# A limit of four indirect DMAs in flight, with a semaphore per sub-tile, in a two-layer graph network kernel

## The chip, the cores and the metric

The kernel runs on one core of a Trainium2 chip. The metric is the device time of one execution in microseconds (us); of several runs the median is taken. Within the core five instruction queues run beside each other: TensorE (PE; its weight loads are shown as PEld), VectorE (DVE), ScalarE (ACT), GpSimd (POOL) and SyncE (SP). SP issues the plain DMAs, GpSimd the indirect ones, which gather or scatter 128 rows by a list of row numbers. Queues meet only at semaphores: a DMA adds 16 to its semaphore when it has landed, an engine's instruction adds 1.

## What is computed

Two message-passing layers over a graph of N = 6250 nodes and E = 100000 edges, sorted by their target `dst`; features are 128 wide. Cut to what matters:

```python
# layer 0: x[row] is gathered through src, x[col] through dst
radial   = gaussian_smearing(edge_weight)                       # 50 values for each edge
h        = silu(concat([x[src], x[dst], radial]) @ Wm1 + bm1)
messages = silu(h @ Wm2 + bm2) @ Wm3 + bm3
out      = segment_sum(messages, dst)
u        = silu(concat([x, out]) @ Wu1 + bu1) @ Wu2 + bu2
x        = layernorm(x + silu(u @ Wi1 + bi1) @ Wi2 + bi2)
# layer 1: attention on edge_attr_128, sums by src and by dst
xt       = logmap0(x)
att      = sigmoid(concat([xt[src], xt[dst], edge_attr]) @ att_w.T + att_b)
support  = xt + segment_sum(xt[src] * att, src) + mean_by(src, edge_attr) + mean_by(dst, edge_attr)
x        = layernorm(x + proj(expmap0(support)))
```

## The kernel before

The edges are cut into M = 196 chunks of 512, each of four sub-tiles of 128 edges (n = 0 to 3). Each engine has its own program, written out by hand, and waits on counted semaphores; a helper (`Eng`) leaves a wait out if the engine has already waited for as much.

**Layer 0** (about 76 to 1290 us of the span) runs in ticks. GpSimd gathers the source rows of chunk i out of the DRAM table `ptab` with four indirect DMAs, one for each sub-tile (`layer_pool`, L1060), into one of NGP = 6 buffers `gp`, which the profile calls `ra`. It may start on chunk i when TensorE has counted up `h1p` for chunk i - 6, at the end of L1324. In the tick of chunk i + 3 TensorE transposes the four sub-tiles into PSUM (L1320, where `v` is the weight and `ident` the moving operand) and adds the product with the radial and target part (L1324). Before the change all four gathers of a chunk count up one semaphore, `gp0` to `gp5` by the buffer, and TensorE waits once, for 64 more, ahead of the first transpose. SP loads beside it, in each tick, a window of `qtab` and of `reld`, and in some ticks the distances and the fill of a DRAM table `gtab` with a pattern (36 writes of 688 KB each in the first half).

**Layer 1** begins before layer 0 has ended. SP loads the 512 rows of `edge_attr_128` of chunk i into one of NE = 8 buffers `row` (`row_load`, L896; `ring` in the profile). ACT completes the rows (L944, L952) and counts up `lb`. GpSimd then scatters them into `gtab` with four indirect DMAs (`rows_pool`, L933). `row_load` of chunk i waits until the scatters of chunk i - 8 have landed; before the change those are counted on `sc0` to `sc7` by the buffer. When all chunks of one of five groups are scattered (`slots_done`), SP loads `gtab` back in units (L1414) and TensorE adds them up (L1651). GpSimd has no other work than these 784 gathers and then 784 scatters, and issues them in this order.

The change touches `row_load`, `slots_done`, `rows_pool`, `layer_pool` and `layer_pe`, and the lists of semaphores. All lines here and in the rows are those of the kernel before.

Of the kernel before, what the change touches and what calls it, by code (L numbers as in the profile page):

```python
# [17 lines left out]
NE, NGP, NOD = 8, 6, 4  # L18
NRD, NVAL, NQW = 6, 3, 4
NWN, NO2, NPR = 4, 4, 2  # L20
# [7 lines left out]
FILL = 4  # L28
NCST = 264
STAGE = 9400  # L30

# [122 lines left out]
class Region:  # L154
# [4 lines left out]
    def take(self, shape, dt, words):  # L159
# [7 lines left out]
        if len(shape) == 3:  # L167
# [6 lines left out]
       "acc0", "lim") + tuple(f"pt{i}" for i in range(6))  # L174
LAYER = (tuple(f"rb{i}" for i in range(3)) + tuple(f"qw{i}" for i in range(NQW)) + tuple(f"gp{i}" for i in range(NGP))
         + tuple(f"wb{i}" for i in range(4))
# [3 lines left out]
         "abt", "abc", "abw")  # L180
ROWS = (tuple(f"ea{i}" for i in range(NE)) + tuple(f"sc{i}" for i in range(NE)) + tuple(f"wn{i}" for i in range(NWN))
        + ("odr", "bwp", "dm", "lb", "rp", "acce", "zacc"))
# [7 lines left out]
def gnn_kernel(nc, A, out):  # L190
# [10 lines left out]
    with ctx:  # L201
# [16 lines left out]
        s = {n: ctx.enter_context(nc.semaphore(n)) for n in PRO + LAYER + NODES + ROWS + REST}  # L218
# [20 lines left out]
        gis = sb("gis", [P, 4, M], i32)  # L239
# [651 lines left out]
        def row_load(e, i):  # L891
            e0 = edge0(i)
            if i >= NE:
                e.wait_ge(s[f"sc{i % NE}"], 64 * (i // NE))
                e.wait_ge(s["rp"], i - NE + 1)
            SP.dma_start(row[i % NE][:, :, 0:H], A["edge_attr_128"][e0:e0 + ME, :].rearrange(  # L896
                "(s p) f -> p s f", p=P)).then_inc(s[f"ea{i % NE}"], 16)
# [17 lines left out]
        def slots_done(e, i):  # L915

            for j in range(NE):
                if i >= j:
                    e.wait_ge(s[f"sc{j}"], 64 * ((i - j) // NE + 1))

        def rows_sp(e, r):
            if 0 <= r + 3 < M:
                row_load(e, r + 3)
            if 0 <= r + 3 < C1:
                window_load(e, r + 3)

        def rows_pool(e, i):
            e.wait_ge(s["idx"], i + 1)
            e.wait_ge(s["idxe"], 4)
            e.wait_ge(s["zf"], 16 * len(FILLS))  # L930
            e.wait_ge(s["lb"], i + 1)
            for n in range(4):
                G.indirect_dma_start(  # L933
                    out=gtab[group_of(i)][:, :], out_offset=bass.IndirectOffsetOnAxis(ap=idx[:, n, i:i + 1], axis=0),
                    in_=row[i % NE][:, n, :], in_offset=None).then_inc(s[f"sc{i % NE}"], 16)

# [111 lines left out]
        def layer_pool(e):  # L1048
            e.wait_ge(s["tp"], 13 * 16)
            e.wait_ge(s["r2"], 3)  # L1050
            e.wait_ge(s["b3"], 48)
            e.wait_ge(s["rb"], 1)
            e.wait_ge(s["c1"], 5)
            e.wait_ge(s["r3"], 5)
            for t in TICKS:
                i = chunk(t, 0)
                if i is not None:
                    e.wait_ge(s["h1p"], i + 1 - NGP)
                    for n in range(4):
                        G.indirect_dma_start(  # L1060
                            out=gp[i % NGP][:, n, :], out_offset=None, in_=ptab[:, :],
                            in_offset=bass.IndirectOffsetOnAxis(ap=gis[:, n, i:i + 1], axis=0)).then_inc(s[f"gp{i % NGP}"], 16)
            for i in range(RE):
                rows_pool(e, i)
# [209 lines left out]
        def layer_pe(e):  # L1274
            settled(e)
            for t in TICKS:
# [38 lines left out]
                if i is not None:  # L1315
                    v, bk = gp[i % NGP], banks[(1, 5)[i % 2]]
                    e.wait_ge(s["h1"], i - 1)
                    e.wait_ge(s[f"gp{i % NGP}"], 64 * (i // NGP + 1))
                    for n in range(4):
                        T.matmul(bk[:, n * P:(n + 1) * P], v[:, n, :], ident, start=(n == 0), stop=False, is_transpose=True,  # L1320
                                 skip_group_check=True)
# [790 lines left out]
```

## Time and profile before

| what | value |
|---|---|
| time, median of 3 runs | 2708.51 us (2707.11 to 2714.91) |
| profiled execution, span | 2669.9 us |
| TensorE busy, matmuls | 1766.1 us, 66% |
| VectorE busy | 1679.0 us, 63% |
| ScalarE busy | 1361.0 us, 51% |
| GpSimd busy | 1498.9 us, 56%, 1572 instructions |
| TensorE's granted clock, mean | 0.761 of full speed |

The profile gives no time of its own for the profiled execution beyond its span; the median of the runs is 38.6 us longer than that span. A share of busy time is a mean over stages: TensorE was busy 78% of each 200 us between 400 and 1000 us and 34% between 1400 and 1600 us.

### The profile page before, as it was taken

The numbers are of one execution on the slowest core, as the hardware profiler recorded it, in microseconds if no ns is written. First come the engines' busy times: TensorE is split into PE (matmuls) and PEld (weight loads), VectorE is DVE, ScalarE is ACT, GpSimd is POOL, SyncE is SP. The second block draws the span as 40 slices with busy tenths as digits, with TensorE's granted clock in tenths as the row PEclk, the third lists the DMA queues.
The fourth block names the chain that finished last, engine by engine and source line by source line (L and its number), as shares of the span: only waits on it lengthen the run. The fifth ranks groups of instructions, "written<-read, shape, count | busy, mean of one in ns | idle before, by whom it ended". The sixth has DMA issues, their size and how long they took to land.

```text
span 2669.9 us, 41647 instructions
## 1 busy us (share of the span) xinstructions
PE 1766.1 (66%) x11127; PEld 1530.4 (57%) x11127; DVE 1679.0 (63%) x5490; ACT 1361.0 (51%) x3965; POOL 1498.9 (56%) x1572
## 2 busy tenths in 40 slices
PE   5677777777878787776643244777775666576770
PEld 5466665655666666565533233677665656576660
DVE  5666666666666677776535334788765555466668
ACT  3666665665666666875425333666643233233224
POOL 3566666665666666655566665566555455555510
PEclk8788888898888778997755556677777677777795
DMA  7465655654333233333433335566555455455541
GB/s 192 122 148 124 150 131 130 148 133 111 88 84 86 84 86 85 87 83 103 133 89 100 87 105 140 160 187 186 171 155 151 147 154 152 142 168 167 172 136 49
DMA packets 337140, 341.98 MB, mean 128 GB/s; under 512 B 67402, under 2 KB 266948, under 8 KB 336898
## 3 DMA queue, kind: packets, MB, share of 16 engines
q1 hardware_dynamic: 283474, 233.47, 33.7%
q0 software_dynamic: 50176, 104.07, 13.2%
q10 hardware_dynamic: 3248, 1.71, 0.3%
q8 instruction: 93, 1.52, 0.2%
q14 instruction: 149, 1.22, 0.1%
HBM read 246.14 MB, written 90.15 MB: 126 GB/s over the span
## 4 chain that ended last, share of the span: by engine, by line
PE 30%; DVE 20%; issue 17%; another core or an unknown queue 15%; ACT 11%; DVEq 3%; SPq 0%; DMA 0%; ACTq 0%
PE bank L1651 8%; PE bank L1010 5%; PE bank L1630 4%; PE bank L1311 3%; DVEq L758 3%; PE bank L1284 3%; PE bank L1324 3%; DVE rt L987 2%; ACT L1093 2%; ACT L779 2%; ACT ring L1093 1%; PE bank L1320 1%; DVE ring L1184 1%; DVE ring L978 1%
## 5 line engine op out<-in xcount | busy, mean ns | idle before, releaser
L933 POOL DMA_INDIRECT gtab<-ring,idx x784 | 753.9, 962 | 556.3 <-ACT ring L952 238.9
L1060 POOL DMA_INDIRECT ra<-ptab,gis x784 | 744.9, 950 | 491.6 <-issue 199.7
L1010 PE MATMUL bank<-ring 128*128 128x78 f32 x1568 | 299.9, 341 | 284.0 <-issue 220.9
L949 ACT ACTIVATE rt<-rt 128x254 f32<-128x254 f32 x536 | 215.4, 403 | 470.7 <-DVE rt L989 347.6
L1010 PEld LDWEIGHTS bank<-ring 128*128 128x128 f32 x1568 | 278.0, 258 | 306.6 <-issue 251.0
L1284 PEld LDWEIGHTS bank<-ring 128*128 128x128 f32 x1568 | 232.9, 215 | 175.9 <-issue 153.8
L1073 ACT ACTIVATE ring<-bank 128x512 f32<-128x512 f32 x196 | 116.3, 594 | 395.3 <-remote 349.0
L1284 PE MATMUL bank<-ring 128*128 128x78 f32 x1568 | 238.1, 293 | 103.4 <-issue 86.4
L1651 PE MATMUL bank<-ring 128*128 128x130 f32 x1312 | 230.7, 332 | 86.5 <-issue 67.2
L1630 PE MATMUL bank<-rt 128*128 128x126 f32 x1072 | 196.6, 328 | 108.0 <-issue 73.8
L1311 PEld LDWEIGHTS bank<-wm,ring 128*128 128x128 f32 x1568 | 250.7, 228 | 25.5 <-issue 10.9
L1651 PEld LDWEIGHTS bank<-ring 128*128 128x128 f32 x1312 | 207.0, 238 | 100.5 <-issue 79.8
L1311 PE MATMUL bank<-wm,ring 128*128 128x128 f32 x1568 | 256.7, 316 | 11.5 <-issue 7.6
L1630 PEld LDWEIGHTS bank<-rt 128*128 128x128 f32 x1072 | 175.9, 240 | 114.1 <-issue 113.9
L1169 DVE TENSOR_TENSOR ra<-ra,bank 128x78 f32 x196 | 46.4, 237 | 234.3 <-issue 107.4
L1559 DVE TENSOR_TENSOR ra<-ra,bank 128x130 f32<-128x130 f32 (+2 forms) x140 | 47.4, 339 | 198.8 <-remote 156.4
L1324 PE MATMUL bank<-ra,ring 128*128 128x512 f32 x264 | 164.2, 709 | 7.5 <-issue 5.1
L944 ACT ACTIVATE ring<-ring 128x206 f32<-128x206 f32 x248 | 90.2, 366 | 149.2 <-issue 81.2
L1320 PE MATMUL bank<-cst,ra 128*128 128x128 f32 x784 | 147.7, 316 | 17.5 <-issue 17.3
L987 DVE SCALAR_TENSOR_TENSOR rt<-cst,rt,bank 128x125 f32<-128x125 f32 x536 | 147.7, 339 | 0.0
L1093 ACT ACTIVATE ring<-bank,bcol 128x512 f32<-128x512 f32 x196 | 134.6, 687 | 19.1 <-remote 15.1
L970 DVE TENSOR_TENSOR ra<-ra,bank 128x78 f32 x196 | 45.7, 233 | 152.4 <-remote 79.7
(274 smaller groups left out, 3817.3 us busy)
## 6 DMA issues: line engine op xcount, KB each, us to landing
ring<-in_edge_attr SPq DMA_DIRECT2D x196, 256.0 KB
ring<-gtab SPq DMA_DIRECT2D x89, 393.0 KB
gtab<-ring SPq DMA_DIRECT2D x36, 687.8 KB
ra<-in_edge_weight SPq DMA_DIRECT2D x132, 128.0 KB
ring<-gtab SPq DMA_DIRECT2D x49, 327.5 KB
ring<-reld SPq DMA_DIRECT2D x196, 78.0 KB
ring<-gtab SPq DMA_DIRECT2D x49, 262.0 KB
ra<-ptab,gis POOLq DMA_INDIRECT x784
```

The source lines that it names most:

```text
L933: G.indirect_dma_start(out=gtab[group_of(i)][:, :], out_offset=bass.IndirectOffsetOnAxis(ap=idx[:, n, i:i + 1], axis=0), in_=row[i % NE][: ...
L949: k = S.activation(prl[i % NPR][:, n, :], prl[i % NPR][:, n, :], ACT.Identity, accum_out=lgs[i % 2][:, n:n + 1])
L987: V.scalar_tensor_tensor(out=v[:, n, H:H + NM], in0=iota[:, 0:NM], scalar=srcm[:, n, i:i + 1], in1=bk[:, n, 0:NM], op0=ALU.is_equal, op1=A ...
L1010: k = T.matmul(bk[:, 256:256 + W], row[i % NE][:, n, 0:H], od2[i % NO2][:, n, :], start=(first and n == 0), stop=(n == 3), skip_group_chec ...
L1060: G.indirect_dma_start(out=gp[i % NGP][:, n, :], out_offset=None, in_=ptab[:, :], in_offset=bass.IndirectOffsetOnAxis(ap=gis[:, n, i:i + 1 ...
L1093: S.activation(h1[i % 2], banks[(1, 5)[i % 2]][:, :], ACT.Silu, bias=bcol[:, 3:4]).then_inc(s["h1"], 1)
L1284: k = T.matmul(small_bank(t)[:, 0:W], val[i % NVAL][:, n, :], ohd[i % NOD][:, n, :], start=(n == 0), stop=(n == 3), skip_group_check=True)
L1311: k = T.matmul(bk[:, n * P:(n + 1) * P], h1[i % 2][:, n * P:(n + 1) * P], wm2[:, :], start=False, stop=True, skip_group_check=True)
L1320: T.matmul(bk[:, n * P:(n + 1) * P], v[:, n, :], ident, start=(n == 0), stop=False, is_transpose=True, skip_group_check=True)
L1324: T.matmul(bk[:, :], qw[i % NQW], rad[i % NRD], start=False, stop=True, skip_group_check=True).then_inc(s["h1p"], 1)
L1630: k = T.matmul(banks[(1, 2)[i % 2]][:, n * P:n * P + NM + 1], lkf[i % 2][:, n * P:(n + 1) * P], tw[i % NLK][:, 0:NM + 1], start=(n == 0), ...
L1651: k = T.matmul(bk[:, j * (H + 2):(j + 1) * (H + 2)], coh1[(u - 4) % NCO][:, j * nk + n, :], ct[(u - 4) % NCT][:, j * nk + n, 0:H + 2], sta ...
```

## The change

Gathers and scatters are counted by sub-tile instead of by buffer: `gp0` to `gp3` and `sc0` to `sc3`, each 16 higher for each chunk. Ahead of its DMA number k (k = 4i + n, gathers and scatters counted apart) GpSimd now waits until DMA k - 4 has landed (`landed`, with FLY = 4). TensorE waits ahead of each of its four transposes for the gather of that sub-tile. `row_load` and the load of a group's first unit wait for the four semaphores of sub-tiles through `slots_done`.

```diff
+FLY = 4
             if i >= NE:
-                e.wait_ge(s[f"sc{i % NE}"], 64 * (i // NE))
+                slots_done(e, i - NE)
                 e.wait_ge(s["rp"], i - NE + 1)
...
         def slots_done(e, i):
 
-            for j in range(NE):
-                if i >= j:
-                    e.wait_ge(s[f"sc{j}"], 64 * ((i - j) // NE + 1))
+            for n in range(4):
+                e.wait_ge(s[f"sc{n}"], 16 * (i + 1))
...
+        def landed(e, name, k):
+
+            if k >= 0:
+                e.wait_ge(s[f"{name}{k % 4}"], 16 * (k // 4 + 1))
...
             for n in range(4):
+                landed(e, "sc", 4 * i + n - FLY)
                 G.indirect_dma_start(
                     out=gtab[group_of(i)][:, :], out_offset=bass.IndirectOffsetOnAxis(ap=idx[:, n, i:i + 1], axis=0),
-                    in_=row[i % NE][:, n, :], in_offset=None).then_inc(s[f"sc{i % NE}"], 16)
+                    in_=row[i % NE][:, n, :], in_offset=None).then_inc(s[f"sc{n}"], 16)
...
                     for n in range(4):
+                        landed(e, "gp", 4 * i + n - FLY)
                         G.indirect_dma_start(
                             out=gp[i % NGP][:, n, :], out_offset=None, in_=ptab[:, :],
-                            in_offset=bass.IndirectOffsetOnAxis(ap=gis[:, n, i:i + 1], axis=0)).then_inc(s[f"gp{i % NGP}"], 16)
+                            in_offset=bass.IndirectOffsetOnAxis(ap=gis[:, n, i:i + 1], axis=0)).then_inc(s[f"gp{n}"], 16)
...
                     e.wait_ge(s["h1"], i - 1)
-                    e.wait_ge(s[f"gp{i % NGP}"], 64 * (i // NGP + 1))
                     for n in range(4):
+                        e.wait_ge(s[f"gp{n}"], 16 * (i + 1))
                         T.matmul(bk[:, n * P:(n + 1) * P], v[:, n, :], ident, start=(n == 0), stop=False, is_transpose=True,
                                  skip_group_check=True)
```

GpSimd's queue where the gathers end and the scatters begin, before (semaphores in brackets are those that an instruction waits for; a row without brackets waits for none):

```order
L1060 DMA ra<-ptab,gis 128x128 [waits h1p]
L1060 DMA ra<-ptab,gis 128x128 x3
L933 DMA gtab0<-ring,idx 51456x131 [waits zf,lb,idxe,idx]
L933 DMA gtab0<-ring,idx 51456x131 x3
L933 DMA gtab0<-ring,idx 51456x131 [waits lb,idx]
```

and now:

```order
L1067 DMA ra<-ptab,gis 128x128 [waits gp0,h1p]
L1067 DMA ra<-ptab,gis 128x128 [waits gp1]
L1067 DMA ra<-ptab,gis 128x128 [waits gp2]
L1067 DMA ra<-ptab,gis 128x128 [waits gp3]
L939 DMA gtab0<-ring,idx 51456x131 [waits zf,lb,idxe,idx]
L939 DMA gtab0<-ring,idx 51456x131 x3
L939 DMA gtab0<-ring,idx 51456x131 [waits sc0,lb,idx]
L939 DMA gtab0<-ring,idx 51456x131 [waits sc1]
L939 DMA gtab0<-ring,idx 51456x131 [waits sc2]
L939 DMA gtab0<-ring,idx 51456x131 [waits sc3]
```

No DMA has moved; each of them, but for the first four gathers and the first four scatters, now waits for the one four places ahead of it.

TensorE's queue in one tick of layer 0, before:

```order
L1311 MATMUL bank2<-wm2,ring 128x128 [waits h1]
L1311 MATMUL bank2<-wm2,ring 128x128 x3
L1320 MATMUL bank1<-cst,ra 128x128 [waits gp0]
L1320 MATMUL bank1<-cst,ra 128x128 x3
L1324 MATMUL bank1<-ra,ring 128x512 [waits qw0,otd]
```

and now:

```order
L1318 MATMUL bank2<-wm2,ring 128x128 [waits h1]
L1318 MATMUL bank2<-wm2,ring 128x128 x3
L1327 MATMUL bank1<-cst,ra 128x128 [waits gp0]
L1327 MATMUL bank1<-cst,ra 128x128 [waits gp1]
L1327 MATMUL bank1<-cst,ra 128x128 [waits gp2]
L1327 MATMUL bank1<-cst,ra 128x128 [waits gp3]
L1331 MATMUL bank1<-ra,ring 128x512 [waits qw0,otd]
```

The order is the same; three transposes of a chunk carry a wait that they did not have.

SP's queue around a row load of layer 1, before:

```order
L1428 DMA rt<-bval 78x1
L896 DMA ring<-in_edge_attr_128 128x4x128 [waits rp,sc5]
L758 TENSOR_LOAD baser [waits h1p]
L758 ISA x2
L1428 DMA rt<-srcq 50x512
```

and now:

```order
L1435 DMA rt<-bval 78x1
L897 DMA ring<-in_edge_attr_128 128x4x128 [waits sc3,sc2,rp,sc1,sc0]
L759 TENSOR_LOAD baser [waits h1p]
L759 ISA x2
L1435 DMA rt<-srcq 50x512
```

A row load waits for five semaphores where it waited for two. In the two built programs, counted over the way that this input takes, instructions that only wait number 186 more on SP's queue, 190 more on GpSimd's and as many as before on TensorE's: there the new waits ride on the transposes themselves.

## Rows read from the trace of the kernel before

**Rows 1.** The profile's page: its span, and by engine the chain that ended last.
```profile
span 2669.9 us, 41647 instructions
...
PE 30%; DVE 20%; issue 17%; another core or an unknown queue 15%; ACT 11%; DVEq 3%; SPq 0%; DMA 0%; ACTq 0%
```

**Rows 2.** The page's groups of GpSimd: busy, mean ns | idle before, main releaser.
```profile
L933 POOL DMA_INDIRECT gtab<-ring,idx x784 | 753.9, 962 | 556.3 <-ACT ring L952 238.9
L1060 POOL DMA_INDIRECT ra<-ptab,gis x784 | 744.9, 950 | 491.6 <-issue 199.7
```

**Rows 3.** Line L1060 alone: GpSimd's longest waits with a named releaser, us and times.
```profile
  PE bank L1324: 85.1, 35
```

**Rows 4.** GpSimd's gathers by time: start, duration, idle before; chunk borders at 225.49 and 230.48.
```profile
225.49 0.94 POOL L1060 DMA_INDIRECT ra<-ptab,gis  x1 [2.19 <-remote]
226.74 0.94 POOL L1060 DMA_INDIRECT ra<-ptab,gis  x1 [0.30 <-issue]
...
229.23 0.95 POOL L1060 DMA_INDIRECT ra<-ptab,gis  x1 [0.30 <-issue]
230.48 0.94 POOL L1060 DMA_INDIRECT ra<-ptab,gis  x1 [0.30 <-issue]
231.73 0.94 POOL L1060 DMA_INDIRECT ra<-ptab,gis  x1 [0.30 <-issue]
```

**Rows 5.** DMA queue of GpSimd, packets and MB: the page's total over the span.
```profile
q0 software_dynamic: 50176, 104.07, 13.2%
```

**Rows 6.** The same queue in windows from 225.49 to 230.48, 234.23 and 235.1.
```profile
q0 software_dynamic: 36, 0.07, 5.7%
...
q0 software_dynamic: 55, 0.11, 4.7%
...
q0 software_dynamic: 76, 0.17, 6.1%
```

**Rows 7.** GpSimd's scatters by time: end of a run of 24, and the next.
```profile
1528.52 0.95 POOL L933 DMA_INDIRECT gtab<-ring,idx  x1 [0.30 <-issue]
1537.96 0.95 POOL L933 DMA_INDIRECT gtab<-ring,idx  x1 [8.48 <-ACT ring L944]
```

**Rows 8.** GpSimd's DMA queue in windows 1528.5 to 1530.6 and 1528.5 to 1532.
```profile
q0 software_dynamic: 64, 0.13, 19.5%
...
q0 software_dynamic: 64, 0.13, 11.7%
```

**Rows 9.** Landing of a direct DMA: count, KB each, median us from issue.
```profile
ptab<-ring SPq DMA_DIRECT2D x12, 256.0 KB, 2.5
```

**Rows 10.** Instructions of L1060 alone in two windows, with counts.
```profile
0.00:470.50 470.50, 269.80 (x284) 0.83 0.59 143
...
100.00:600.00 500.00, 314.78 (x333) 0.86 0.58 137
```

**Rows 11.** Instructions of L1320 alone up to 494.85 us: matmuls, then weight loads.
```profile
0.00:494.85 494.85, 55.43 (x281) 44.84 (x282) 0.83 0.59 143
```

**Rows 12.** L933 alone, 1600 to 2400 us.
```profile
1600.00:2400.00 800.00, 447.14 (x466) 0.72 0.56 159
```

**Rows 13.** TensorE's weight loads by time: L1297 and L1311 carry a met wait.
```profile
880.21 0.10 PEld L1297 LDWEIGHTS bank<-ring,ltb 128*128 128x128 bf16 x1
880.24 0.10 PEld L1299 LDWEIGHTS bank<-ring,onesb 128*128 128x128 bf16 x1
880.26 0.10 PEld L1307 LDWEIGHTS bank<-bm2r,onesb 128*128 128x128 bf16 x1
880.29 1.07 PEld L1311 LDWEIGHTS bank<-wm,ring 128*128 128x128 f32 x8
```

**Rows 14.** SP's own waits, 1600 to 2400 us: total, times, longest.
```profile
SPq L758 <- remote: 173.5, 34, 11.5
```

**Rows 15.** SP's queue by time where it issues slowly: start, duration.
```profile
1646.55 0.70 SPq L1414 DMA_DIRECT2D ring<-gtab  x1
```

**Rows 16.** GpSimd by time: the last scatter of all.
```profile
2546.14 0.96 POOL L933 DMA_INDIRECT gtab<-ring,idx  x1 [0.30 <-issue]
```

More of the change, by code:

```diff
@@ L174 @@
        "acc0", "lim") + tuple(f"pt{i}" for i in range(6))
-LAYER = (tuple(f"rb{i}" for i in range(3)) + tuple(f"qw{i}" for i in range(NQW)) + tuple(f"gp{i}" for i in range(NGP))
+LAYER = (tuple(f"rb{i}" for i in range(3)) + tuple(f"qw{i}" for i in range(NQW)) + tuple(f"gp{i}" for i in range(4))
          + tuple(f"wb{i}" for i in range(4))
@@ L180 @@
          "abt", "abc", "abw")
-ROWS = (tuple(f"ea{i}" for i in range(NE)) + tuple(f"sc{i}" for i in range(NE)) + tuple(f"wn{i}" for i in range(NWN))
+ROWS = (tuple(f"ea{i}" for i in range(NE)) + tuple(f"sc{i}" for i in range(4)) + tuple(f"wn{i}" for i in range(NWN))
         + ("odr", "bwp", "dm", "lb", "rp", "acce", "zacc"))
```

## The prediction

> **What bounds the kernel now.** I read the chain that ended last first, to see which queues are on it: TensorE, VectorE and ScalarE, with stalls of unknown origin; GpSimd is not named at all and SP stands at 0% [rows 1]. Then GpSimd's groups: 784 gathers and 784 scatters, each about 0.95 us long, with 492 and 556 us of idle time before them [rows 2]. In layer 0 this idle time is for the most part a wait for TensorE, which frees a buffer at the end of L1324 [rows 3]; in layer 1 the largest part ends with ScalarE, which completes the rows [rows 2]. So GpSimd follows the other engines in both stages. Its rate says the same: 333 gathers in 500 us are 1.50 us each, 6.0 us for a chunk [rows 10], and 466 scatters in 800 us are 1.72 us each, 6.9 us for a chunk [rows 12], while GpSimd left alone starts one every 1.25 us [rows 4], 5.0 us for a chunk.
>
> **The limit of four.** What matters is how long an indirect DMA takes from its start on GpSimd to its landing, against the 5.0 us after which GpSimd comes to the fourth one behind it. The profile gives no landing time for indirect DMAs, but it counts the packets of GpSimd's queue: 50176 for 1568 DMAs, 32 each [rows 5]. The typical case: a scatter starts at 1528.52 us and GpSimd then rests [rows 7]. From 1528.5 to 1530.6 us the queue starts 64 packets, those of this scatter and of the one before, and up to 1532 us not one more [rows 8]. So it took 2.1 us. I counted all 1568 in this way, taking packets in the order of their starts. The median is 2.6 us, 95% take under 4.9 us, and the longest is 8.2 us.
>
> The longest shows what the change does at its worst. A gather starts at 226.74 us [rows 4]. From 225.49 to 230.48 us there are 36 packets, the 32 of the gather ahead and 4 of this one; at 234.23 us there are 55, still short of 64, and at 235.1 us there are 76 [rows 6]. It landed at 235.0 us. The gather four places behind it started at 231.73 us [rows 4] and would now be held for 3.3 us. Over all DMAs, 36 of 1568 started before the one four places ahead had landed, the first at 111.3 us and the last at 2518.0 us, 32 of them between 100 and 600 us, where the table is filled. The sum is **21 us of holding**, on GpSimd alone. The semaphore's way and GpSimd's restart come on top, and these packets don't show them. With 0.76 us added to each landing and the holds carried forward the sum is 40 us, and no gather starts more than 4 us late; with 2 us added it is 185 us, and the worst gather is 22 us late. I take the 40 us. The only nearby row with a semaphore's time in it is a direct DMA of 256 KB, landed 2.5 us after its issue [rows 9], which leaves no room for 2 us of semaphore alone.
>
> **Who waits for GpSimd in layer 0.** TensorE's transposes, behind which L1324 and everything after it in TensorE's queue stand. The cover is the ring of six buffers. GpSimd has started 284 gathers by 470.50 us [rows 10], the last of chunk 70 among them. TensorE comes to the first transpose of that chunk, the 281st, just before 494.85 us [rows 11]: 24 us later. Less the longest landing, 8.2 us, 16 us remain; worked out for each of the 196 chunks from its own landing, this chunk has the least, 19.4 us. A shift of 4 us is hidden. If the cover were gone, 21 to 40 us would be added. For the same reason **the finer wait gains nothing**: a transpose can't start earlier on a gather that has long landed.
>
> **TensorE's added waits.** 588 more (196 times three), none an instruction of its own. The trace has the same form: L1297's and L1311's first weight load carry a wait that is met. L1297 to L1299 is 0.03 us, L1299 to L1307, where none waits, 0.02 us, and L1307 to L1311 0.03 us [rows 13]. So a met wait costs 0 to 0.01 us, all of them 0 to 6 us. I take 0, since the rows' last digit is all that differs. A gain is excluded: nothing is taken from TensorE.
>
> **GpSimd's added waits.** 190 instructions that only wait, and waits riding on nearly all DMAs. At 230.48 us a chunk begins, with a wait for `h1p` that was met: its distance from the gather before is 1.25 us, as it is to the next, which has no wait [rows 4]. So 0 to 0.01 us each. Even 0.30 us each, the whole gap between two DMAs [rows 4], would be 1.2 us in a chunk, hidden in layer 0 by the 1.0 us that GpSimd idles for each chunk (6.0 less 5.0) and by the 16 us.
>
> **Layer 1.** Four of the 36 holds are here, 1.2 us in sum. Behind a held scatter stand only later scatters. Who waits for these: SP's row load of eight chunks on, which comes three chunks early, so five chunks or 34 us later, and the first unit of a group. The last scatter of all starts at 2546.14 us [rows 16], with the one four places ahead landed 3 us before, so it isn't held. SP has 186 more waiting instructions on 188 row loads. Behind them stand the windows, lookups and units. A slow slot on SP is 0.70 us long [rows 15], so the price lies between 0 and 0.70 times 186 = 130 us of SP's queue. SP idles 173.5 us in 800 us in one of its waits alone [rows 14], 1.5 us for each of 117 chunks, and loads rows and windows three chunks ahead. I take 0 for the path.
>
> **The sum.** 0 (holds, hidden) + 0 to 6 us (TensorE) + 0 (SP, hidden) on a span of 2669.9 us [rows 1]. The 38.6 us outside the span stay, so the median of 2708.5 us stays: **2709 us**. About 0.3%, or 8 us, is what a measurement of this kernel can tell from no change; the three runs lie 7.8 us apart.
>
> **Rivals.** *One, slower: the semaphore comes late.* Held DMAs are released by the semaphore, not by the data. If it came 4 us after the packets that I counted, a gather would take some 7.0 us in the fill stage instead of 3.0 us and set the pace there: 1.0 us above TensorE's 6.0 us, for 84 chunks less the 19 us of cover, +65 us; with 3 us it would be about +10 us. It decides from about 2 us of delay, where the cover is used up. I price it in between, +30 us: 2739 us. For it speaks that 76 gathers in 100 to 600 us have less than 1 us to spare; against it the direct DMA's 2.5 us [rows 9]. The Trainium skill ("Perfetto Trace Analysis", section on the HWDGE DMA instruction) says that the last descriptor, which counts up the semaphore, waits until the write before it is confirmed, and that this can take surprisingly long where the target is HBM. That speaks against the scatters above all; by it layer 1 would be the stage that slows. In this trace the two scatters' packets have all started within 2.1 us [rows 8], with nothing behind them, so a long delay isn't seen.
>
> *Two, slower: SP is late.* Between 1237 and 1644 us there are 54 row loads that wait; at 0.70 us each, with SP's windows last for VectorE, that is +38 us, 2747 us. It decides where SP loses its three chunks of lead. For it: SP's slow slots. Against: SP is at 0% of the chain [rows 1] and idles [rows 14].
>
> *Three, faster: gentler bursts.* While gathers are held, SP's loads share the DMA engines with fewer of them. Each of the 32 holds in the fill stage might free a third of a microsecond for a load that TensorE waits for: -10 us, 2699 us. Against: the bursts are the same in the 98% of cases where nothing is held.
>
> *That the change does not do what it says* is nearly the forecast itself: in 1532 of 1568 cases the limit isn't reached.
>
> There is a second rule of the Trainium skill against the change ("SBUF — State Buffer", "SBUF: two separate sides"): a VectorE copy can keep GpSimd from writing descriptors, and a DMA of 620 ns took 3100 ns. By it an indirect DMA would take 2.5 us longer now and then, 5.1 us instead of 2.6 us, just at the limit, with a hold of 0.1 us each time; the trace has gathers of 0.95 us with little spread [rows 2, 4], so this isn't seen.
>
> **How the numbers follow.** No measurable change 0.78; rival one 0.07, rival two 0.07, rival three 0.08. The forecast's own range is 2701 to 2717 us, from 8 us to either side. Those three tails hold 0.22; I widen a little into the slower ones, to 2700 and 2720 us. Faster by over 0.3%: 0.08; within: 0.78; slower: 0.14.
>
> **What would show it.** GpSimd's first gather of a chunk is still released by TensorE's L1324 in most chunks, holds by a DMA stand between 100 and 600 us and sum to 20 to 60 us; L1320 has no wait for a DMA; the four transposes still follow each other without a gap; 284 gathers are started by about 470 us. It is wrong if GpSimd's idle time before L1060 grows by more than 100 us, if TensorE waits at L1320, or if the chunk's pace between 1237 and 2400 us changes by more than 0.05 us.

## The result and the profile after

The changed kernel takes **2721.79 us** (median of 20 runs, 2694.86 to 2746.58) against 2707.52 us (20 runs, 2686.55 to 2726.97) for the kernel before. The ratio is **1.0052, 95% interval 1.0030 to 1.0075**: slower by about 14 us, a little outside the predicted range of 2700 to 2720 us and on the side to which the forecast gave 0.14.

The page of the changed kernel, with its span and the chain that ended last by engine (it answers [rows 1]), the groups of GpSimd (as [rows 2]; the scatters are now L939, the gathers L1067) and of the transposes, now L1327:

```profile
span 2725.2 us, 41925 instructions
...
PE 27%; issue 19%; DVE 17%; another core or an unknown queue 14%; ACT 8%; DMA 6%; POOL 3%; DVEq 3%; SPq 0%; ACTq 0%; POOLq 0%
...
L939 POOL DMA_INDIRECT gtab<-ring,idx x784 | 754.7, 963 | 562.9 <-issue 492.1
L1067 POOL DMA_INDIRECT ra<-ptab,gis x784 | 746.2, 952 | 532.0 <-issue 209.6
...
L1327 PE MATMUL bank<-cst,ra 128*128 128x128 f32 x784 | 149.2, 308 | 65.8 <-issue 39.7
```

GpSimd and its DMAs, absent before, are 9% of the chain. I call it a hold where the limit keeps GpSimd from starting a gather, and the lead the time from the landing of a chunk's last gather to TensorE's first transpose of that chunk. What GpSimd waits for ahead of the gathers and what TensorE waits for at its transposes, up to the end of layer 0 (us in total, times, longest; compare [rows 3]):

```profile
POOL ra L1067 <- DMA ra<-ptab,gis: 103.0, 46, 5.6
```

```profile
PE bank L1327 <- DMA ra<-ptab,gis: 25.8, 18, 5.0
```

So 46 gathers are held by a DMA, for 103 us, where I had worked out 40 us. By 470.50 us 271 gathers are started where [rows 10] has 284 (281 in the control that follows):

```profile
0.00:470.50 470.50, 258.38 (x271) 0.83 0.56 139
```

One hold, as the chain of waits has it (start, length, what):

```profile
164.75 7.21 DMA ra<-ptab,gis
171.96 0.02 issue
171.98 0.02 POOLq L151
172.00 0.70 issue
172.70 0.94 POOL ra L1067
```

The gather that starts at 164.75 us lands 7.21 us later, and the one four places behind starts 0.74 us after that. While the fills run, such a hold comes about every second tick, as the fills do.

For the experiments I use one mark: the start of the first scatter, at which GpSimd has done all gathers. It is 1247.4 us in a second profile of the kernel before (span 2709.6 us, below called the control), and 1278.9 us after the change. Each of the other kernels has one profile. In five of them in which no gather is held (the control, the scatters' half and its repeat, eight in flight, SP's waits) the mark lies between 1247.0 and 1249.1 us, but on the page of before at 1237.3 us. So a difference of ten microseconds between two kernels says little, one of twenty or thirty does.

```profile
1247.39 0.99 POOL L933 DMA_INDIRECT gtab<-ring,idx  x1 [0.30 <-issue]
```

```profile
1278.92 0.99 POOL L939 DMA_INDIRECT gtab<-ring,idx  x1 [0.30 <-issue]
```

The spans differ by 15.6 us at the end (2709.6 and 2725.2): layer 0 loses 32 us, what follows gives some back.

### The profile page after: what moved, and what is told of

The parts are those of the page before. It is cut to its first block, busy times and chain, and to the rows that moved or that the text cites. A ratio compares the mean times of both kernels' runs of the same rounds, so it can differ in the third digit from the quotient of the medians.

```text
span 2725.2 us, 41925 instructions
## 1 busy us (share of the span) xinstructions
PE 1745.2 (64%) x11029; PEld 1499.7 (55%) x11127; DVE 1677.0 (62%) x5490; ACT 1362.6 (50%) x3965; POOL 1501.1 (55%) x1572
## 3 DMA queue, kind: packets, MB, share of 16 engines
q14 instruction: 152, 1.25, 0.2%
## 4 chain that ended last, share of the span: by engine, by line
PE 27%; issue 19%; DVE 17%; another core or an unknown queue 14%; ACT 8%; DMA 6%; POOL 3%; DVEq 3%; SPq 0%; ACTq 0%; POOLq 0%
DMA ra<-ptab,gis 6%; PE bank L1658 5%; PE bank L1016 5%; PE bank L1318 4%; PE bank L1331 3%; PE bank L1291 3%; DVE rt L993 3%; POOL ra L1067 3%; DVEq L759 2%; PE bank L1637 2%; PE bank L1327 2%; DVE ring L984 1%; DVE rt L987 1%; DVE ring L1541 1%
## 5 line engine op out<-in xcount | busy, mean ns | idle before, releaser
L939 POOL DMA_INDIRECT gtab<-ring,idx x784 | 754.7, 963 | 562.9 <-issue 492.1
L1067 POOL DMA_INDIRECT ra<-ptab,gis x784 | 746.2, 952 | 532.0 <-issue 209.6
L1016 PEld LDWEIGHTS bank<-ring 128*128 128x128 f32 x1568 | 277.8, 257 | 325.3 <-issue 263.4
L1291 PEld LDWEIGHTS bank<-ring 128*128 128x128 f32 x1568 | 227.6, 213 | 149.5 <-issue 105.5
L1318 PEld LDWEIGHTS bank<-wm,ring 128*128 128x128 f32 x1568 | 241.9, 218 | 94.9 <-issue 82.8
L1658 PE MATMUL bank<-ring 128*128 128x130 f32 x1312 | 222.0, 323 | 79.7 <-issue 40.5
L1658 PEld LDWEIGHTS bank<-ring 128*128 128x128 f32 x1312 | 199.0, 231 | 89.9 <-issue 48.7
L1327 PE MATMUL bank<-cst,ra 128*128 128x128 f32 x784 | 149.2, 308 | 65.8 <-issue 39.7
L1176 DVE TENSOR_TENSOR ra<-ra,bank 128x78 f32 x196 | 46.4, 237 | 231.0 <-issue 141.9
L1331 PE MATMUL bank<-ra,ring 128*128 128x512 f32 x264 | 156.6, 679 | 7.5 <-issue 6.0
L1327 PEld LDWEIGHTS bank<-cst,ra 128*128 128x128 f32 x784 | 110.7, 162 | 76.6 <-issue 49.2
```

The source lines that it names most:

```text
L939: G.indirect_dma_start(out=gtab[group_of(i)][:, :], out_offset=bass.IndirectOffsetOnAxis(ap=idx[:, n, i:i + 1], axis=0), in_=row[i % NE][: ...
L1016: k = T.matmul(bk[:, 256:256 + W], row[i % NE][:, n, 0:H], od2[i % NO2][:, n, :], start=(first and n == 0), stop=(n == 3), skip_group_chec ...
L1067: G.indirect_dma_start(out=gp[i % NGP][:, n, :], out_offset=None, in_=ptab[:, :], in_offset=bass.IndirectOffsetOnAxis(ap=gis[:, n, i:i + 1 ...
L1291: k = T.matmul(small_bank(t)[:, 0:W], val[i % NVAL][:, n, :], ohd[i % NOD][:, n, :], start=(n == 0), stop=(n == 3), skip_group_check=True)
L1318: k = T.matmul(bk[:, n * P:(n + 1) * P], h1[i % 2][:, n * P:(n + 1) * P], wm2[:, :], start=False, stop=True, skip_group_check=True)
L1331: T.matmul(bk[:, :], qw[i % NQW], rad[i % NRD], start=False, stop=True, skip_group_check=True).then_inc(s["h1p"], 1)
```

## Experiments

Three theories to begin with. **First:** the limit holds gathers until the lead over TensorE is used up, and TensorE then waits for gathers. **Second:** the scatters' limit or SP's waits. **Third:** the added waits themselves, on TensorE and GpSimd.

**Control: the kernel before once more**, unchanged.

> The kernel before, once more, as a control: its profile before came from an execution whose span, 2669.9 us, is shorter than any of the 20 timed runs (2686.6 to 2727.0 us), so a second profile is needed to compare stages. All theories: the same time, ratio 1.000 within its interval, span 2690 to 2725 us; gathers' cover at TensorE's first transpose 15 us or more in every chunk, no wait of TensorE for a gather.

Measured 0.9989 (0.9958 to 1.0021).

**Each half alone.** The gathers' half has the changes in `layer_pool` and `layer_pe` only, the scatters' half those in `rows_pool`, `row_load` and `slots_done` only.

```diff
+                        landed(e, "gp", 4 * i + n - FLY)
...
+                landed(e, "sc", 4 * i + n - FLY)
```

> The gathers' half of the change alone: limit of four and semaphores by sub-tile for the gathers, waits of the transposes; scatters, row loads and unit loads as before. Theory 1 (the limit holds gathers in the fill stage until the cover of 19 us is eaten, and TensorE then waits for gathers): all of the loss, +14 us, ratio 1.003 to 1.0075; TensorE waits 15 to 40 us at the transposes for gathers, between 100 and 600 us. Theory 2 (the scatters' limit and SP's 186 added waits cost it in layer 1): 0, ratio 1.000.

> The scatters' half alone: limit of four and semaphores by sub-tile for the scatters, row loads and unit loads wait for four semaphores; gathers and TensorE as before. Theory 1: 0, ratio 1.000 within its interval, no wait of TensorE for a gather. Theory 2: all of the loss, +14 us.

Measured: the gathers' half **1.0088 (1.0054 to 1.0122)**, first scatter at 1269.7 us, 64.8 us of holds; the scatters' half **0.9962 (0.9938 to 0.9986)**, first scatter at 1247.7 us. Together that is +0.50%, the whole change is +0.52%. The loss is the gathers' limit. The second theory falls, and SP's waits cost nothing that shows.

**Eight gathers in flight** instead of four, on eight semaphores, all waits kept.

```diff
-FLY = 4
+FLY, GFLY = 4, 8
...
-                        landed(e, "gp", 4 * i + n - FLY)
+                        landed(e, "gp", 4 * i + n - GFLY, GFLY)
```

> The change with eight gathers in flight instead of four, on eight semaphores; the same number of waits on GpSimd and TensorE, scatters as in the change. Theory 1: a gather lands, semaphore and restart included, 3 to 9.5 us after its start, under the 10 us after which the eighth behind it comes, so next to nothing is held: ratio 1.000, no wait of TensorE for a gather. Theory 3 (the added waits on TensorE and GpSimd cost it, not the limit): +14 us as in the change.

Measured 0.9981 (0.9949 to 1.0013), first scatter at 1249.1 us. As many waits, but no holds and no loss: the third theory falls for GpSimd.

**Two gathers in flight.**

```diff
+FLY, GFLY = 4, 2
```

> The change with two gathers in flight instead of four (scatters stay at four). GpSimd is then held at nearly every gather, so the pace of layer 0 gives directly how long landing and restart take together: a chunk takes twice that time. With the 0.76 us that the prediction added to a landing of 2.6 us a chunk takes 6.7 us, 0.5 us above the 6.2 us of before, and the kernel some 100 us longer. With the 2.2 us that the profile of the changed kernel suggests it takes 9.6 us, and the kernel is 600 to 700 us longer. TensorE would wait for gathers throughout layer 0. If the limit costs nothing and only the added waits do (third theory), the kernel stays within 1% of the changed one.

Measured 2936.57 us in a single run, 237 us above the kernel before, nearer to the first figure than to the second. The chain shows why:

```profile
312.17 2.38 DMA ra<-ptab,gis
314.55 0.33 issue
314.88 0.94 POOL ra L1067
...
317.02 2.33 DMA ra<-ptab,gis
319.35 0.49 issue
319.85 6.90 DMA ra<-ptab,gis
```

A landing takes 2.3 to 2.4 us as a rule and now and then 6.9 us; GpSimd starts 0.3 to 0.5 us later. The restart is cheap; what the prediction had too small are the long landings.

**Waiting once** ahead of the first transpose, for all four sub-tiles, beside the gathers' half.

```diff
                     for n in range(4):
                         e.wait_ge(s[f"gp{n}"], 16 * (i + 1))
+                    for n in range(4):
                         T.matmul(bk[:, n * P:(n + 1) * P], v[:, n, :], ident, start=(n == 0), stop=False, is_transpose=True,
```

> The gathers' half of the change, with TensorE waiting for all four sub-tiles ahead of the first transpose, as before, instead of for one ahead of each. First theory (the held gathers cost it): the same as the gathers' half, ratio 1.006 to 1.012, perhaps 1 to 2 parts in a thousand more since no transpose can start on an early sub-tile. Third theory (the waits on the transposes cost it): back to 1.000.

Measured 1.0090 (1.0060 to 1.0120), as the gathers' half: TensorE's finer waits neither cost nor bring anything. The third theory is out.

**Fills spread**, in the changed kernel and, as a control, in the kernel before.

```diff
-                if 8 <= t < 8 + 2 * len(FILLS) and t % 2 == 0:
-                    q, b0, b1, r0, r1 = FILLS[(t - 8) // 2]
+                if 8 <= t < 8 + 4 * len(FILLS) and t % 4 == 0:
+                    q, b0, b1, r0, r1 = FILLS[(t - 8) // 4]
```

> The changed kernel, with the fills of the DRAM table issued in every fourth tick instead of every second: the same 36 writes, spread over twice the time. First theory (the limit holds gathers for some 1.3 us per chunk while the fills run, more than the 1.0 us that GpSimd idles per chunk, until the lead is used up): with half as many fills per chunk the holds fall to about 0.6 us per chunk, GpSimd's idle time takes them, the lead stays above 10 us, and the ratio to the kernel before is 0.995 to 1.001. Third theory (the added waits cost it): it stays at 1.005. If each fill costs the same hold and these can't be made up between, the lead is used up later and the ratio is about 1.004.

> The kernel before with the table fills in every fourth tick instead of every second, no limit: the control for the spread fills under the limit, which kept the gathers' lead at 20 us throughout and was still 0.54% slower. If spreading the fills is what cost that, this kernel has a ratio of 1.004 to 1.007 and layer 0 ends some 30 us later than in the kernel before. If the limit costs time in a way that doesn't go through the lead, the ratio is 0.998 to 1.002.

Measured: with the limit **1.0054 (1.0019 to 1.0088)**, without it 1.0000 (0.9978 to 1.0022). This is where my first theory failed. Worked out as in the prediction, no chunk's gathers land less than 19.5 us ahead of its first transpose (for the gather read below that count is 2 us too kind), and TensorE's waits for them, in all of layer 0, are

```profile
PE bank L1327 <- DMA ra<-ptab,gis: 5.5, 5, 1.2
```

and yet the first scatter comes at 1277.2 us, against 1252.5 us in its control. GpSimd was held for 79.4 us in 41 times. The holds cost time although TensorE has its data.

**A ring of 14 gather buffers** up to chunk 139 (eight of them in the rows' buffers, idle until layer 1), limit of four.

```diff
+    return i % (NGP + NE) if i < LONG else i % NGP
...
+        gp += [r[:, :, 0:H] for r in row]
```

> The change with a ring of 14 gather buffers instead of 6 up to chunk 139: eight more lie in the rows' buffers, which layer 1 uses later. The limit of four and all waits stay. First theory (the holds use up the lead, and only then TensorE waits): the holds stay at 50 to 80 us, but the lead starts at some 60 us and is not used up, TensorE's transposes wait under 5 us for a DMA, and the ratio is 0.996 to 1.001. If the held gathers or the waits cost time in another way, it stays at 1.005 although TensorE has no wait for a gather.

Measured **1.0140 (1.0108 to 1.0172)**, first scatter at 1298.7 us. With a lead of over 36 us up to chunk 139, TensorE waits 5.0 us for gathers, in 5 times:

```profile
PE bank L1342 <- DMA ra<-ptab,gis: 4.6, 4, 1.7
...
PE bank L1342 <- DMA ring<-ptab,gis: 0.4, 1, 0.4
```

So the loss does not need a used-up lead, and the first theory falls as its explanation. In the change itself the lead was used up as well: TensorE waits there 18 times for gathers, 25.8 us. But this kernel also fills its longer ring in one run of gathers while TensorE starts, so it needed a control: **the long ring with eight in flight**, where nothing is held.

> The control for the long ring: 14 gather buffers up to chunk 139, eight gathers in flight, so that nothing is held, with GpSimd free to run ahead. New theory: TensorE's instructions come slowly (one in some 0.7 us, with no wait on record) while GpSimd issues more than about eight gathers in a row without a pause; a hold costs nothing by itself, but the run of gathers that makes up for it afterwards does. By it this kernel loses some 30 us in the first 14 chunks, where GpSimd fills the longer ring in one run beside TensorE's first ticks (ratio 1.005 to 1.012), and nothing later. If the holds themselves cost the time, the ratio is 0.998 to 1.002.

Measured 1.0070 (1.0040 to 1.0101), first scatter at 1269.9 us. TensorE comes to chunk 14 at 196 us instead of 159 us, and there the loss is made. The holds of the limit, 87.0 us, cost 1298.7 less 1269.9, 29 us, on top.

**Runs of 16 gathers:** the same kernel, with GpSimd starting only when the buffers of four chunks are free.

```diff
+                    if i < LONG and i % 4 == 0:
+                        e.wait_ge(s["h1p"], user_before(i + 3) + 1)
```

> The same with GpSimd waiting, ahead of every fourth chunk up to 139, until the buffers of four chunks are free: it then issues 16 gathers in a row, 20 us, and pauses 4 us; nothing is held by a DMA and the lead stays above 30 us. New theory (long runs of gathers slow TensorE): TensorE's idle time without a recorded wait grows from 220 us in layer 0 to well over 250 us, and the ratio is 1.01 to 1.04. If only holds cost time, or only a lead that is used up, it is the same as the long ring without the groups of four, within 0.3%.

Measured **1.0896 (1.0847 to 1.0945)**, more than twice what I thought possible, with nothing held and a lead of over 70 us from chunk 14 to 139. Here it can be seen how TensorE runs while GpSimd issues gathers, and after. GpSimd by time, the end of one run and the start of the next:

```profile
308.54 0.94 POOL L1084 DMA_INDIRECT ring<-ptab,gis  x1 [0.31 <-issue]
309.79 0.95 POOL L1084 DMA_INDIRECT ring<-ptab,gis  x1 [0.30 <-issue]
321.64 0.95 POOL L1084 DMA_INDIRECT ring<-ptab,gis  x1 [10.91 <-PE bank L1348]
```

TensorE in the same stretch (start, time, line, tile, count, idle time before):

```profile
305.75 0.19 PE L1318 MATMUL bank<-ring 128*128 128x49 bf16 x1
306.82 0.18 PE L1318 MATMUL bank<-ring 128*128 128x49 bf16 x1 [0.89 <-issue]
308.92 0.18 PE L1318 MATMUL bank<-ring 128*128 128x49 bf16 x1 [1.92 <-issue]
311.79 0.20 PE L1318 MATMUL bank<-ring 128*128 128x49 bf16 x1 [2.68 <-issue]
313.87 0.20 PE L1321 MATMUL bank<-ring,ltb 128*128 128x49 bf16 x1 [1.89 <-issue]
...
317.80 1.01 PE L1308 MATMUL bank<-ring 128*128 128x78 f32 x8
...
321.20 1.01 PE L1308 MATMUL bank<-ring 128*128 128x78 f32 x8
```

The two halves of it, each with busy time and instructions of TensorE, its weight loads, VectorE, ScalarE and GpSimd:

```profile
306.80:313.90 7.10, 0.59 (x4) 0.32 (x4) 0.93 (x3) 0.00 (x0) 3.02 (x4) 0.73 0.57 129
313.90:321.60 7.70, 7.48 (x49) 6.63 (x50) 6.18 (x22) 7.42 (x11) 0.00 (x0) 0.80 0.27 83
```

At the end of the run TensorE issues 4 matmuls in 7.1 us, one to three microseconds apart, and "issue" says that it waits for nothing on record. Soon after GpSimd has stopped it issues 49 in 7.7 us and a chunk takes 3.4 us. The granted clock, 0.73 and 0.80, doesn't explain a factor of ten.

The control shows the same in small. GpSimd issues eight gathers, the last at 412.47 us, and pauses; TensorE crawls from 411 to 414.8 us and is then quick again:

```profile
412.47 0.95 POOL L1060 DMA_INDIRECT ra<-ptab,gis  x1 [0.30 <-issue]
415.32 0.95 POOL L1060 DMA_INDIRECT ra<-ptab,gis  x1 [1.90 <-remote]
```

```profile
411.95 0.18 PE L1294 MATMUL bank<-ring 128*128 128x49 bf16 x1 [0.51 <-issue]
413.39 0.20 PE L1294 MATMUL bank<-ring 128*128 128x49 bf16 x1 [1.25 <-issue]
414.80 0.24 PE L1294 MATMUL bank<-ring 128*128 128x49 bf16 x2 [1.21 <-issue]
414.87 0.22 PE L1297 MATMUL bank<-ring,ltb 128*128 128x49 bf16 x1
```

In the changed kernel, such a crawl lasts from 202 to 226 us; GpSimd, behind a hold that ended at 193.67 us, issues 23 gathers with gaps of at most 0.5 us, until 222 us:

```profile
206.61 0.37 PE L1318 MATMUL bank<-wm,ring 128*128 128x128 f32 x1 [1.87 <-issue]
208.73 0.37 PE L1318 MATMUL bank<-wm,ring 128*128 128x128 f32 x1 [1.74 <-issue]
210.84 0.37 PE L1318 MATMUL bank<-wm,ring 128*128 128x128 f32 x1 [1.74 <-issue]
```

**Shorter runs in the kernel before.** Could the interference be used the other way? GpSimd zeroes a small tile of its own ahead of each chunk and waits for it, once or twice (PAUSE is 1 or 2); or, in a third kernel, the third gather of a chunk waits for TensorE's second products (`h2p`).

```diff
+                    for _ in range(PAUSE):
+                        G.memset(idle[:, :], 0.0).then_inc(s["idle"], 1)
+                        e.wait_ge(s["idle"], PAUSE * i + _ + 1)
```

```diff
+                        if n == 2:
+                            e.wait_ge(s["h2p"], i - 6)
```

> The kernel before, where GpSimd writes zeros to a small tile of its own ahead of each chunk's gathers and waits for that write: a pause of perhaps 0.3 to 0.5 us after every four gathers. Without it GpSimd issues eight in a row in the steady state. If TensorE is slowed by runs of more than about six gathers, a pause that breaks them gives TensorE its rate back, and GpSimd's own pace of 5.3 to 5.5 us a chunk becomes the limit: up to 0.5 us a chunk or 100 us less in layer 0, a ratio of 0.96 to 0.99. If a pause this short breaks nothing, or GpSimd's share of the time counts and not the length of the run, the ratio is 0.997 to 1.003.

> The same with two such writes and waits in a row: a pause of some 0.7 to 1 us a chunk, so 5.7 to 6.0 us for GpSimd's chunk. If a break of the run helps and needs more than one write, this one shows it, with a ratio of 0.97 to 0.995. If only the number of gathers counts, it is 0.997 to 1.01, the upper end where GpSimd's chunk comes to over 6.0 us.

> The kernel before, where the third gather of each chunk waits until TensorE is through its second group of products in the tick after the one that freed the buffer. That paces GpSimd by TensorE in halves of a chunk without a fixed pause. If shorter runs help TensorE, the ratio is 0.97 to 0.995; if TensorE passes both points so quickly that the wait is always met, it is 0.998 to 1.002.

Measured 1.0007 (0.9977 to 1.0037), **1.0109 (1.0074 to 1.0145)** and 0.9996 (0.9960 to 1.0032). None is a gain. The pauses are shorter than I had thought, since the write lies in the gap of 0.30 us between two gathers: with two of them the border of a chunk goes from 1.25 to 1.61 us,

```profile
301.68 0.96 POOL L1065 DMA_INDIRECT ra<-ptab,gis  x1 [0.30 <-issue]
302.63 0.39 POOL L1062 MEMSET idle<- 128x64 f32 x2
303.29 0.95 POOL L1065 DMA_INDIRECT ra<-ptab,gis  x1 [0.27 <-issue]
```

0.36 us more, 70 us in 196 chunks; and the first scatter comes at 1273.1 us, 26 us late, although every run is broken after four gathers. So it isn't only the length of a run: a delay of GpSimd of a third of a microsecond a chunk is paid for too.

**Holds by hand.** That left one question, whether the limit matters at all or only the delay. The kernel before, no limit, seven such writes (PAUSE is 7) ahead of every second chunk up to chunk 96.

```diff
+                    for j in range(PAUSE if i % 2 == 0 and i < 98 else 0):
+                        G.memset(idle[:, :], 0.0).then_inc(s["idle"], 1)
+                        e.wait_ge(s["idle"], PAUSE * (i // 2) + j + 1)
```

> The kernel before, no limit and no new wait on a DMA, in which GpSimd writes zeros to a small tile of its own seven times, each waited for, ahead of the gathers of every second chunk up to chunk 96: some 2.1 us of delay 49 times, 103 us in all, about what the changed kernel's gathers are held for while the fills run, and as often. If a delay of GpSimd costs layer 0 a third of its length, whatever causes it and although TensorE has gathers in hand, the first scatter starts 30 to 40 us later than in the kernel before (1247 us) and the ratio is 1.005 to 1.015. If the cost is in the limit itself (its semaphores, or the gathers' place among the other transfers), or if GpSimd's 1.0 us of idle time a chunk takes the delay, the ratio is 0.998 to 1.003.

Measured **1.0089 (1.0055 to 1.0122)**, first scatter at 1268.7 us. One delay, between two chunks, is 299.37 less 296.73 less the usual 1.25, 1.39 us:

```profile
296.73 0.95 POOL L1065 DMA_INDIRECT ra<-ptab,gis  x1 [0.30 <-issue]
297.68 1.42 POOL L1062 MEMSET idle<- 128x64 f32 x7
299.37 0.95 POOL L1065 DMA_INDIRECT ra<-ptab,gis  x1 [0.27 <-issue]
```

Most are of this size, a few are 1.63 us; 49 times 1.39 us is 68 us, less than the 103 us that I had planned. No gather is held, TensorE waits for none, and the lead is nearly 18 us or more throughout. The delay alone does it.

Set side by side (delay: the held time less 0.30 us for each hold, which is the usual gap, or the writes' delay times their number; late: the first scatter against the control, for fills spread and long ring against their own controls):

| kernel | GpSimd's delay | first scatter late | share |
|---|---|---|---|
| one write a chunk | 25 us | 2 us | 0.07 |
| gathers' half | 54 us | 22 us | 0.41 |
| fills spread | 67 us | 25 us | 0.37 |
| by hand, seven writes | 68 us | 21 us | 0.31 |
| two writes a chunk | 70 us | 26 us | 0.37 |
| long ring | 74 us | 29 us | 0.39 |
| waiting once | 80 us | 29 us | 0.36 |
| the change | 89 us | 32 us | 0.35 |

But for the smallest, a microsecond of delay costs layer 0 three to four tenths of one, whatever caused it. The mark has moved by 10 us between two profiles of one kernel, so the shares can't be told from each other, and whether the 25 us of the first line are free stays open. The share of the change, in which TensorE waits for gathers, is no higher than that of fills spread, in which it hardly does. Two in flight stands apart (404 us of delay, 251 us late): there TensorE waits for gathers, 435.0 us.

**The scatters' half.** It was faster, so I repeated it, and tested SP's added waits by themselves (three more, already met, ahead of each row load of the kernel before).

```diff
+                for _ in range(3):
+                    SP.wait_ge(s[f"sc{i % NE}"], 64 * (i // NE))
```

> The scatters' half once more, which gave 0.9962 (0.9938 to 0.9986). If the limit on scatters is a gain of 0.4%, it comes out at 0.994 to 0.998 again; if that was chance, it lies within 0.998 to 1.002.

> The kernel before, with three more waits on SP ahead of each row load, each already met: 188 more waiting instructions there, as many as the scatters' half adds, and no limit anywhere. The scatters' half was 0.4% faster than before. If SP's added waits did that (by a later start of its loads), this kernel is 0.3 to 0.5% faster too; if the limit on scatters did it, or chance, the ratio is 0.998 to 1.002. If SP's waits are dear, as the second rival had it, it is 1.01.

Measured 0.9964 (0.9931 to 0.9996) for the repeat and 1.0021 (0.9996 to 1.0046) for SP's waits. The gain of some 10 us is there twice, and SP's waits don't make it. **This half alone is the fastest version found**, ahead of both kernels. That the limit breaks up long runs of scatters would fit what the gathers show, but no run tests it; the cause stays open.

## Why the prediction was wrong

**Right:** in layer 0 the limit is reached almost only in the stage of the fills; TensorE's added waits cost nothing (waiting once: no difference) and the finer wait gains nothing; a met wait on GpSimd is free (eight in flight); SP's waits cost nothing that shows, rival two didn't come.

**The failing step, first part: how long a gather takes to land.** I counted the packets of GpSimd's queue in the order of their starts, 32 to a DMA [rows 5, 6], and got 21 us of raw holding. By that count the gather of 164.75 us, the 77th, has all its packets started by 170 us, since 77 times 32 is 2464:

```profile
q0 software_dynamic: 2465, 5.06, 11.5%
```

Its semaphore came at 171.96 us. With several DMAs in flight the packets of later ones can fill up the count while some of the earlier one's are still outstanding: at 171.9 us, ten of the 2560 packets of the 80 gathers started were still to come, and the count can't tell whose.

```profile
q0 software_dynamic: 2550, 5.24, 11.7%
```

The Trainium skill ("DMA: Bandwidth & Descriptors", section on why a DMA increments its semaphore by 16) says that up to 16 engines finish a DMA independently and the semaphore counts them all; by that a landing is the slowest engine's, which a count over all engines can't see, and the 2 us here agree. The 0.76 us that I added for semaphore and restart, which no row of before shows, was large enough for the restart: 0.74 us in the chain above, 0.3 to 0.5 us with two in flight. So the term that was too small is the landing, 103 us of holding in place of 40 us. In layer 1, where I had 1.2 us, 23 scatters are held for 20.3 us, and the scatters' half shows no loss from it. The two scatters of [rows 8] had nothing behind them that could fill the count.

**The failing step, second part: "hidden by the ring".** I took 16 to 24 us of lead and the 1.0 us that GpSimd idles for each chunk as cover, and put the holds at nothing; they cost layer 0 32 us. In the change the lead didn't even last, but that isn't the point: fills spread, long ring and holds by hand keep it at some 18 us and more, and are late all the same. GpSimd's idle time wasn't spare. [rows 3] names TensorE for 85 of the 492 us only (200 us are the gaps of 0.30 us between gathers), so that the idle time is for the most part a wait for TensorE was read into it. As I see it now, TensorE in its turn gets on best in GpSimd's pauses, so the two set the pace together, about two chunks in 12 us, and a delay in one is not made up in the other. Shown is that a delay costs time without any limit, that grouping the same gathers into runs of 16 costs the kernel 9%, and that TensorE is ten times slower at the end of such a run than after it. That the second and third explain the first is argued, not shown; two writes a chunk cost as much, although every run is broken after four gathers.

The sign was in [rows 1]: 17% "issue" and 15% "unknown queue", a third of the chain that ended last, with no engine's name on it. I called it stalls of unknown origin and went on as if the rest were the bound.

Of the prediction's own tests, the sum of the holds (20 to 60 us, measured 103) and TensorE's wait at its transposes told; GpSimd's idle time before its gathers didn't, since it grew by 40 us only, from 491.6 [rows 2] to 532.0 us: the holds took the place of waits for TensorE.

**Rival one** had the place and, at 30 us, the size of what layer 0 lost (32 us; the kernel lost 14 us). How much of that its mechanism earned is open: a landing is later than the packets that I counted, and in the change the cover is used up, as it says; but whether data or semaphore come late these packets can't tell, and the same loss comes where the cover is kept. The size is luck in part. **Rival three** expected a gain in layer 0 that isn't there; the gain that exists, that of the scatters' half, comes after the first scatter.

**The time outside the span:** I read 38.6 us there. A run's span is only 1.8 us shorter than its time (2725.2 and 2727.01 us for the profile after). The page of before was thus of an execution of about 2671.7 us, an estimate (2669.9 and 1.8 us), faster than any of the 20 timed runs; the first scatter is 10 us earlier in it. The forecast, made against the median, didn't suffer from it.

## What to carry to other kernels

A count of packets gave too early a landing where other DMAs of the queue were in flight; read a wait that ended with the DMA instead, and look at the long cases beside large transfers. An engine that "follows" and has idle time may still set the pace: before that time is used as cover, look whether the unnamed part of the chain coincides with its work, and put a delay of known size into it, which is one cheap run. A limit that is hardly ever reached isn't free where it is reached in the stage that has no time to give.

## What the runs showed that I had not expected

- TensorE can crawl at one instruction in 0.7 to 2.8 us with no wait on record while GpSimd issues gathers back to back, 4 matmuls in 7.1 us, and recover when GpSimd pauses, 49 in 7.7 us. How GpSimd does this is open. The Trainium skill ("Runtime: NRT & Kernel Launch", section on instruction fetch mechanics) says that each engine fetches its instructions by DMA in blocks of 16 KiB; the profile's page has 93 such packets in a queue of their own. The trace of the changed kernel speaks against them: between 202 and 226 us, while TensorE crawls, it has packets of the queues of GpSimd and SP only and none of an instruction queue:

```profile
q0 software_dynamic: 579, 1.16, 18.2%
q1 hardware_dynamic: 39, 0.06, 0.7%
```

- Grouping the same gathers in runs of 16, where the kernel before issues eight as a rule, made the kernel 9% slower than the one before and 8% slower than the long ring without the groups; breaking the eight into fours or less brought nothing.
- A gather of 64 KB beside the fills of 688 KB lands in about 7 us instead of 2.3 us, and the limit of four then holds the queue behind it, about once for each fill: 46 holds with 36 fills, and 41, some 25 us apart, where the fills are spread.
